# Adding the attention's row to x on GpSimd, tile by tile

### What does this kernel compute?

```python
xn = layernorm(x)                                   # no weights
q, k, v = split(xn @ Wqkv.T + Wqkv_b)               # 32 heads of 8, no softmax
ctx = groupnorm_per_head((q @ k.T) @ v) * gn_w + gn_b
attn = ctx @ out_w.T + out_b
h = einsum(mix(xn), W1) + b1                        # 9 paths
idx = argmax(tanh(mix(xn) @ Wo1 + bo1) @ Wo2 + bo2) # one path for each token
ffn = layernorm(xn + (h @ W2 + b2)[idx]) * gamma + beta
out = x + attn + ffn
```

### Which lines change?

GpSimd adds the row to x in place, one tile at a time (rows_added), and combine waits for the two additions of its pair. The product of 65 rows at the end of each attention tile is gone, and with it the rounded row, its low part and the ones it was multiplied with. The row is now made on all 128 partitions. On GpSimd hidden_low(8) goes ahead of z_pow(0).

```diff
@@ gpsimd
+            def rows_added(t):
+
+                if t == 0:
+                    pool.wait_ge(attn_row_ready, 1)
+                nc.gpsimd.tensor_tensor(x_sb[:, t, :], x_sb[:, t, :], attn_row[:, :], ALU.add).then_inc(x_row_ready, 1)
...
             hidden_low(7)
+            hidden_low(8)
             z_pow(0)
-            hidden_low(8)
             hidden_low(9)
+            rows_added(0)
+            rows_added(1)
+            rows_added(2)
             z_pow(1)
+            rows_added(3)
+            rows_added(4)
+            rows_added(5)
+            rows_added(6)
+            rows_added(7)
             z_pow(2)
             z_pow(3)
@@ vector
             def row_biases():
                 dve.wait_ge(late_in, 16)
-                link(nc.vector.tensor_copy(row_ones[:, :], part_rows[0:ROW_PARTS, :].to_broadcast([ROW_PARTS, P])))
-                nc.vector.memset(row_ones[ROW_PARTS - 1:ROW_PARTS, :].bitcast(F32), 0.0)
-                nc.vector.tensor_tensor(row_bias[:, :], beta[0:ROW_PARTS, :], out_b[0:ROW_PARTS, :],
-                                        ALU.add).then_inc(prep_ready, 1)
+                nc.vector.tensor_tensor(row_bias[:, :], beta, out_b, ALU.add).then_inc(prep_ready, 1)
...
             def attention_row():
                 dve.wait_ge(row_done, 1)
                 dve.wait_ge(prep_ready, 1)
-                link(nc.vector.tensor_tensor(attn_row[:, :], ps_row[0:ROW_PARTS, 0:D], row_bias[:, :], ALU.add))
-                link(nc.vector.tensor_copy(row_parts[:, :], attn_row[:, :]))
-                nc.vector.tensor_tensor(row_parts[32:33, :], attn_row[32:33, :], row_parts[32:33, :].bitcast(F32),
-                                        ALU.subtract).then_inc(attn_row_ready, 1)
+                nc.vector.tensor_tensor(attn_row[:, :], ps_row[:, 0:D], row_bias[:, :], ALU.add)\
+                    .then_inc(attn_row_ready, 1)
...
                 dve.wait_ge(z_rstd_ready, p + 1)
+                dve.wait_ge(x_row_ready, 2 * (p + 1))
@@ tensor
                 split_mm(ps,
                          [(xnT_hi[:, c, toks], xnT_lo[:, c, toks], attn_hi[:, c, :], attn_lo[:, c, :])
-                          for c in range(DC)], ended=False)
-                mm(ps, row_ones[:, :], row_parts[:, :], start=False, stop=True)\
-                    .then_inc(attn_ready, 1)
+                          for c in range(DC)]).then_inc(attn_ready, 1)
...
-                    last = mm(ps_row[0:ROW_PARTS, 0:D], gn_shift[:, c:c + 1].to_broadcast([P, ROW_PARTS]), outwT[:, c, :],
+                    last = mm(ps_row[:, 0:D], gn_shift[:, c:c + 1].to_broadcast([P, P]), outwT[:, c, :],
```

More of the change, by code:

```diff
@@ L23 @@
 SPLIT_ROWS = 65
-ROW_PARTS = 65
 WARM = 16
@@ L38, in columns @@
     late = places([("feature_rank", NJ), ("rank", E), ("bo2", E), ("wo2", E),
-                   ("part_rows", 1), ("rows", 2 * D), ("b2", D), ("head_mask", P), ("head_mean", P), ("beta", D), ("out_b", D),
+                   ("rows", 2 * D), ("b2", D), ("head_mask", P), ("head_mean", P), ("beta", D), ("out_b", D),
                    ("gamma", D)])
@@ L90, in block_kernel @@
         ident_bf = sb("ident_bf", [P, P], BF16)
-        row_bias = sb("row_bias", [ROW_PARTS, D])
+        row_bias = sb("row_bias", [P, D])
         minus_half = sb("minus_half", [P, 1])
@@ L101, in block_kernel @@
             part(early_sb, early_at, n) for n in ("ident", "bq", "gnw", "gnb", "tap", "b1", "bo1")]
-        feature_rank, rank, bo2, wo2, part_rows, rows, b2, head_mask, head_mean, beta, out_b, gamma = [
+        feature_rank, rank, bo2, wo2, rows, b2, head_mask, head_mean, beta, out_b, gamma = [
             part(late_sb, late_at, n) for n in (
-                "feature_rank", "rank", "bo2", "wo2", "part_rows", "rows", "b2", "head_mask",
+                "feature_rank", "rank", "bo2", "wo2", "rows", "b2", "head_mask",
                 "head_mean", "beta", "out_b", "gamma")]
@@ L171, in block_kernel @@
         attn_lo = sb("attn_lo", [P, DC, D], F32R)
-        attn_row = sb("attn_row", [ROW_PARTS, D])
-        row_parts = sb("row_parts", [ROW_PARTS, D], F32R)
-        row_ones = sb("row_ones", [ROW_PARTS, P], F32R)
+        attn_row = sb("attn_row", [P, D])
         bank = [ctx.enter_context(nc.psum_tensor(f"ps_bank{i}", [P, 512], F32)) for i in range(8)]
@@ L218, in block_kernel @@
              "path_rows_ready")]
-        (ffn_ready, z_ready, z_var_ready, z_rstd_ready, combined, attn_ready, out_ready, xnT_hi_ready,
+        (x_row_ready, ffn_ready, z_ready, z_var_ready, z_rstd_ready, combined, attn_ready, out_ready, xnT_hi_ready,
          xnT_lo_ready) = [sem(n) for n in (
-             "ffn_ready", "z_ready", "z_var_ready", "z_rstd_ready", "combined", "attn_ready",
+             "x_row_ready", "ffn_ready", "z_ready", "z_var_ready", "z_rstd_ready", "combined", "attn_ready",
              "out_ready", "xnT_hi_ready", "xnT_lo_ready")]
```

### What did one profiled run look like?

How to read it: one execution, slowest core, us unless ns; L and a number is a source line. 1 busy time by engine, 2 the same in 40 slices (tenths; PEclk the granted TensorE clock), 3 DMA queues, 4 the chain that set the end, 5 groups by cost and what they waited for, 6 DMA issues and landing times.

```text
span 68.0 us, 1169 instructions; the slowest of 8 cores (67.1 to 68.0 us)
## 1 busy us (share of the span) xinstructions
PE 63.0 (93%) x385; PEld 52.4 (77%) x385; DVE 53.9 (79%) x162; ACT 33.0 (48%) x58; POOL 26.3 (39%) x33
## 2 busy tenths in 40 slices
PE   3999997999999999999999999999999999999900
PEld 1333795989889864699888787999999999999800
DVE  4575775899999939947777997789967999799950
ACT  0443339999588699596990593993030000000000
POOL 3127464700000049124491089199398500500400
PEclk9999999999999999999999999999999999999999
DMA  0987389999983000000000000000000002200454
GB/s 0 269 138 206 80 229 284 283 270 278 322 257 140 0 0 10 0 0 0 0 5 0 0 0 10 0 0 0 0 0 0 0 10 87 67 5 0 154 173 136
DMA packets 3014, 5.80 MB, mean 85 GB/s; under 512 B 432, under 2 KB 2480, under 8 KB 2880
## 3 DMA queue, kind: packets, MB, share of 16 engines
q1 hardware_dynamic: 2400, 5.13, 25.7%
q10 hardware_dynamic: 576, 0.52, 2.4%
q0 software_dynamic: 32, 0.07, 1.4%
HBM read 4.68 MB, written 1.05 MB: 84 GB/s over the span
## 4 chain that ended last, share of the span: by engine, by line
PE 91%; DVE 2%; issue 1%; DVEq 1%
PE ps_bank L921 24%; PE ps_bank L997 13%; PE ps_bank L1162 10%; PE ps_bank L958 8%; PE ps_bank L1093 5%; PE ps_bank L978 4%; PE ps_bank L981 3%; PE ps_bank L984 3%; PE ps_bank L946 3%; PE ps_bank L928 3%; PE ps_bank L1011 2%; PE ps_bank L1041 1%; PE ps_bank L1042 1%; PE ps_bank L1109 1%; PE ps_bank L1104 1%
## 5 line engine op out<-in xcount | busy, mean ns | idle before, releaser
L306 POOL TENSOR_TENSOR hm_lo<-hm,hm_hi 128x512 fp32r<-128x512 f32 (+1 forms) x10 | 12.7, 1287 | 9.4 <-ACT hm_hi L419 9.4
L997 PE MATMUL ps_bank<-xm,w_sb 128*128 128x256 f32 x40 | 9.7, 383 | 0.0
L921 PE MATMUL ps_bank<-w_hi,hm_hi 128*128 128x256 f32 x32 | 9.5, 296 | 0.0
L921 PE MATMUL ps_bank<-w_hi,hm_lo 128*128 128x256 f32 x32 | 9.0, 281 | 0.0
L921 PE MATMUL ps_bank<-w_lo,hm_hi 128*128 128x256 f32 x32 | 9.0, 280 | 0.0
L631 DVE SCALAR_TENSOR_TENSOR hm<-chosen,late_sb,ps_bank 128x512 f32<-128x512 bf16 (+1 forms) x10 | 7.0, 741 | 1.2 <-ACT chosen L387 1.1
L997 PEld LDWEIGHTS ps_bank<-xm,w_sb 128*128 128x128 f32 x40 | 7.1, 190 | 1.0 <-DVE xm L566 0.2
L1162 PE MATMUL ps_bank<-warm 128*128 128x512 bf16 x16 | 6.5, 596 | 1.2 <-DVE warm L809 1.2
L311 POOL TENSOR_TENSOR w_lo<-w_sb,w_hi 128x256 fp32r<-128x256 f32 x4 | 2.8, 727 | 11.6 <-ACT w_last L407 11.6
L321 POOL TENSOR_TENSOR z_rstd<-z_var,minus_half 128x2 f32<-128x2 f32 x4 | 3.4, 858 | 9.8 <-DVE z_var L777 9.8
L394 ACT ACTIVATE ps_bank<-ps_bank,early_sb 128x512 f32<-128x512 f32 (+1 forms) x10 | 6.2, 654 | 1.2 <-PE ps_bank L984 1.2
(11 more groups left out here) (141 smaller groups left out, 145.4 us busy)
## 6 DMA issues: line engine op xcount, KB each, us to landing
w_sb<-w SPq DMA_DIRECT2D x2, 640.0 KB, 9.0
attn_w_sb<-attn_w SPq DMA_DIRECT2D x1, 1280.0 KB, 9.6
late_sb<-late SPq DMA_DIRECT2D x1, 896.0 KB, 11.8
out<-x_sb SPq DMA_DIRECT2D x3, 256.0 KB, 2.4
x_sb<-x ACTq DMA_DIRECT2D x4, 128.0 KB, 4.8
x_sb<-x SPq DMA_DIRECT2D x4, 128.0 KB, 4.2
out<-x_sb SPq DMA_DIRECT2D x2, 128.0 KB, 1.8
early_sb<-early POOLq DMA_DIRECT2D x1, 73.0 KB, 4.7
```

The costliest lines, as they stand in the source:

```text
L306: nc.gpsimd.tensor_tensor(hm_lo[g][0:r, j, :], hm[0:r, j, :], hm_hi[g][0:r, j, :].bitcast(F32), ALU.subtract).then_inc(hm_lo_ready, 1)
L921: last = mm(ps, a, r, start=(i == 0 and not started), stop=(i == len(todo) - 1 and ended))
L997: last = mm(ps_h[n][:, toks], w1_sb[:, c, chunk(j)], xm[:, c, GT * g + PT * first:GT * g + PT * (first + pairs)], start=(c == 0), stop=(c ...
```

### How fast was the old version?

| what | value |
|---|---|
| timed runs | 70.65, 78.17, 78.43 us (median 78.17) |
| span of the profiled execution, slowest of 8 cores | 68.0 us |
| spans of the 8 cores | 67.1 to 68.0 us |
| granted TensorE clock of the 8 cores | 0.990 to 1.000 |
| TensorE busy | 63.0 us (93%) |
| VectorE busy | 53.9 us (79%) |
| ScalarE busy | 33.0 us (48%) |
| GpSimd busy | 26.3 us (39%) |
| chain that ended last, by engine | TensorE 91%, VectorE 2% |
| GpSimd subtraction of 128x256 (L311), mean | 727 ns |
| GpSimd subtraction of 128x512 (L306), mean | 1287 ns |

### What was expected?

VectorE was taken to bound the end: some 1.0 us less TensorE work worth close to nothing, the second combine and the end some 0.2 us late. The median was put at 78.1 us, range 70.4 to 79.0, covering the earlier runs' spread.

### Did it help?

The kernel now needs 2.8% more time.

The changed kernel takes 72.34 us (median of 4 runs, 71.94 to 72.53). The four runs of the kernel before lie at 70.28, 70.65, 78.17 and 78.43 us. Ratios and medians here leave out the disturbed runs, near 77 and 78 us, which some kernels have and in which some cores show a granted clock near 0.84. The ratio is 1.028, with a 95% interval of 1.022 to 1.033: slower.

The account below looks back on a forecast made before the run.

Parts of the forecast that it names:

- VectorE sets the end: Behind 51.5 us VectorE is all but busy to the end; removing about 1.0 us of TensorE products is worth close to nothing.
- The four VectorE operations less: Two shorter operations of the attention row and two of its preparation lie where VectorE waits for TensorE later anyway.
- The additions' price on GpSimd: Eight added GpSimd additions of 128x256 take 0.73 us each, by the subtraction of that shape in the table.
- The step that failed: Fourth addition ends at 55.2 us; the second combine, wanting to start at 55.08, and the end come some 0.2 us late.
- have room: On GpSimd, the last four of the eight additions have room; no delay was put on them.
- The rival in the prediction: Additions take 1.27 us, the second combine waits until 57.4, median 80.4 us; slower by over 2% had chance 0.15.
- no change that counts: Whole kernel: time within 2% of before, chance 0.70; faster by over 2% 0.15, slower by over 2% 0.15.

### Why was the prediction wrong?

**VectorE sets the end: right.** The prediction said that VectorE waits for TensorE for the last time at the z rows of pair 1, and that the end is VectorE's from there, so that taking some 1.0 us of products from TensorE is worth close to nothing. With the additions taken out, and the eight products still gone, the kernel took 70.11 us against 70.09 (ratio 1.0017, interval 0.9975 to 1.0059). VectorE's stretch from the z rows of pair 1 to the last two adds became shorter by 0.10 us, 13.49 to 13.39.

**The four VectorE operations less: worth nothing, as forecast.** What the two of them in the attention's row freed was even taken back: with hidden_low(8), a GpSimd subtraction, ahead of z_pow(0), the tiny z_var of pair 0 (128x2) takes 1.62 us instead of 0.17 and ends at 50.15 us, 0.03 behind that subtraction. It costs nothing, because VectorE still waits for ScalarE a little later, 0.46 us instead of 0.66.

**The additions' price on GpSimd: near, but it wasn't the price that counts.** They were put at 0.73 us; the first three took 2.13 us together, the five others 4.20, or 0.84 each.

**The step that failed: a combine can be late only by its wait for the additions of its own tiles, and the last four additions "have room".** The prediction took GpSimd's work as something that VectorE meets only at a semaphore, and put its price at a wait of some 0.2 us (0.1 by its own times, 55.2 against 55.08) for the fourth addition, ahead of the combines of pair 1. That wait never showed: the fourth addition ended at 56.25 us, and the first combine of pair 1 began at 56.46, right behind the combine before it. What cost time was the overlap. A combine that begins beside an addition takes 0.96 us instead of 0.48. Three of the four combines of pairs 0 and 1 were hit, one by the fourth addition and two by the first two of the last four, which had no room. The four together took 3.12 us instead of 1.67, and the stretch that sets the end 14.89 us instead of 13.49. This is the main cause of the measured slowdown: 1.4 us of the 1.77 us between the medians when both kernels were timed again (71.97 and 70.20).

That it is the reading, and not a wait, four changes show. Leaving out the last four additions, on which none of these combines waits, took the four combines to 2.15 us and the whole to 70.51 us. Additions of other tiles, that nobody waits for, left it at 3.11 us and 71.73 us. Memsets in place of these, which read nothing, brought it back to 1.67 us and 70.34 us. And all eight additions, the last four moved beside VectorE operations with one SBUF input, gave 2.16 us and 70.99 us, and those operations kept their times; so it is not the additions' computing either.

The Trainium skill states the rule on its page "SBUF — State Buffer", section "Who interferes with whom": "A DVE instruction with two SBUF inputs contends with a GpSimd instruction that reads SBUF, not with one that only writes it". The traces agree on both halves, 0.96 against 0.48 us beside an addition and no change beside a memset. The combine reads z and x, both in SBUF; the z rows and the attention's add read one operand from PSUM, and kept their 0.68 us for 128x512 beside additions.

**The rival in the prediction had the right side and the wrong reason.** It let the additions take 1.27 us, so that the combines of pair 1 would wait for the fourth and the time come to 80.4 us. The additions took 0.73 to 0.92 us, and the wait was no part of the loss: with additions that nobody waits for, the stretch was the same.

**The forecast's range** ran from 70.4 to 79.0 us and held the 72.34, but that was luck: it was made to cover the spread of the runs before, and its median, 78.1 us, lay 5.8 us above the measured time. The outcome, slower by 2.8% where no change that counts was forecast, was missed. About 0.4 us of the difference are not explained by the stretch; the profiles put them ahead of the first product of the hidden layer, and no run tells what they come from; with the memsets in place of the additions some 0.3 us are left over as well.

### What carries over to other kernels?

Before work goes to an idle GpSimd, list what VectorE does in the same microseconds: here each combine, with two SBUF operands, that began beside a GpSimd addition took 0.48 us more, and no wait in the profile names the reason; it shows only as a longer busy time of the same instruction, so compare the mean of one line before and after. Put such work beside operations that read one operand from PSUM, as the z rows and the attention's add here; z_var, a small operation with one SBUF input, was held too, by a subtraction beside it (1.62 us instead of 0.17). And when the chain of waits runs through TensorE, look for the last time that the engine behind it is idle: some 1.0 us taken from TensorE after that point bought 0.1 us here.

### What did the runs show of the hardware that was not expected?

- Two engines with no data in common hold each other up: with additions of other tiles VectorE's 128x256 combine took 0.96 us where it began beside one, 0.48 without, and an addition beside combines up to 0.93 instead of 0.73. Beside GpSimd memsets the combine kept its 0.48.
- The two take turns. Each held combine ends 0.28 to 0.29 us behind the end of the addition beside which it began (88 of 88, on all cores of the five profiles with such additions), and each addition that begins beside a combine ends 0.59 to 0.61 us behind that combine. So the price seems to be set by when the other's instruction ends, and not by the combine's own 0.48 us; no run with other sizes tests that. Two such turns of the changed kernel:

```profile
55.39 0.86 POOL L325 TENSOR_TENSOR x_sb<-x_sb,attn_row 128x256 f32<-128x256 f32 x1
55.58 0.96 DVE L797 SCALAR_TENSOR_TENSOR x_sb<-z,z_rstd,x_sb 128x256 f32<-128x256 f32 x1
...
57.09 0.92 POOL L325 TENSOR_TENSOR x_sb<-x_sb,attn_row 128x256 f32<-128x256 f32 x1
57.34 0.96 DVE L797 SCALAR_TENSOR_TENSOR x_sb<-z,z_rstd,x_sb 128x256 f32<-128x256 f32 x1
```

- A single small VectorE operation can be held much longer: z_var, 128x2 and one input, took 1.59 to 1.68 us instead of 0.17 in every kernel here with hidden_low(8) ahead of z_pow(0), on every core. It began beside one GpSimd subtraction, got no turn when that one ended 0.34 to 0.42 us later, and ended 0.03 us behind the next one (below, in the changed kernel). The Trainium skill, on its page "SBUF — State Buffer", section "Who interferes with whom", counts `tensor_scalar` among the operations that can enter a two-port mode and contend, when their operands meet the conditions. The rows show that it was held; in which mode it ran they don't show.

```profile
47.62 1.28 POOL L303 TENSOR_TENSOR hm_lo<-hm,hm_hi 128x512 fp32r<-128x512 f32 x1
48.53 1.62 DVE L783 TENSOR_SCALAR z_var<-z_mv 128x2 f32<-128x2 f32 x1
48.87 1.26 POOL L303 TENSOR_TENSOR hm_lo<-hm,hm_hi 128x512 fp32r<-128x512 f32 x1
```
